# Second and third layer norm applied by ScalarE instead of VectorE

**Profile.** How to read it: one execution, slowest core, us unless ns; L and a number is a source line. 1 busy time by engine, 2 the same in 40 slices (tenths; PEclk the granted TensorE clock), 3 DMA queues, 4 the chain that set the end, 5 groups by cost and what they waited for, 6 DMA issues and landing times. The chain is left out here.

```text
span 233.1 us, 4473 instructions
## 1 busy us (share of the span) xinstructions
PE 195.8 (84%) x1300; PEld 166.6 (71%) x1300; DVE 169.8 (73%) x429; ACT 107.3 (46%) x284; POOL 110.1 (47%) x204
## 2 busy tenths in 40 slices
PE   0698696799797988998899989989576999999875
PEld 0675575578696967786777778767454998898774
DVE  0788679977978888988899887643489748576563
ACT  2354146367284477447645765563534423232200
POOL 3846799989897765586555530011195000000000
PEclk9999999959987999999999999999979999999999
DMA  6590010100100000000000000000000001002021
GB/s 164 119 327 17 18 34 1 38 17 17 37 0 1 0 0 0 0 0 0 0 0 3 0 1 3 0 0 4 0 0 0 3 0 67 0 0 67 0 87 51
DMA packets 4991, 6.28 MB, mean 27 GB/s; under 512 B 761, under 2 KB 4153, under 8 KB 4978
## 3 DMA queue, kind: packets, MB, share of 16 engines
q1 hardware_dynamic: 3794, 3.90, 5.4%
q0 software_dynamic: 768, 1.57, 2.6%
q10 hardware_dynamic: 416, 0.64, 1.1%
HBM read 4.54 MB, written 1.57 MB: 26 GB/s over the span
## 5 line engine op out<-in xcount | busy, mean ns | idle before, releaser
L445 ACT ACTIVATE p<-ps_s,nmax 128x128 f32<-128x128 f32 x96 | 26.6, 376 | 23.2 <-DVE nmax L649 23.2
L353 POOL TENSOR_TENSOR ve<-mv,eps_sb 128x1 f32<-128x1 f32 x48 | 11.1, 232 | 51.8 <-DVE mv L569 51.6
L355 POOL TENSOR_TENSOR rstd<-ve,half_neg 128x1 f32<-128x1 f32 x48 | 28.1, 586 | 3.8
L796 PE MATMUL ps_qkv<-wqkv_hi,x1T 128*128 128x288 f32 x96 | 21.8, 341 | 4.5 <-ACT qkT L497 4.4
L921 PE MATMUL ps_s<-w_parts,hT_hi 128*128 128x384 f32 x72 | 22.0, 359 | 2.3 <-DVE hT_lo L706 1.3
L858 PEld LDWEIGHTS ps_pv<-vaug,pT 128*128 128x128 f32 x192 | 23.5, 192 | 0.1
L858 PE MATMUL ps_pv<-vaug,pT 128*128 128x33 f32 (+1 forms) x192 | 22.9, 270 | 0.0
L580 DVE TENSOR_TENSOR x_parts<-x,x_parts 128x192 fp32r<-128x192 f32 x32 | 15.0, 496 | 9.7 <-ACT x_parts L440 9.7
L574 DVE TENSOR_SCALAR x<-H,mv,rstd 128x192 f32<-128x192 f32 (+1 forms) x32 | 14.6, 458 | 10.2 <-POOL rstd L355 10.2
L796 PEld LDWEIGHTS ps_qkv<-wqkv_hi,x1T 128*128 128x128 f32 x96 | 16.4, 217 | 7.4 <-ACT x1T L490 6.1
L704 DVE CAST hT_hi<-h_act 128x512 fp32r<-128x512 f32 x24 | 11.8, 491 | 12.7 <-PE ps_pv L923 12.7
(11 more groups left out here) (126 smaller groups left out, 491.6 us busy)
## 6 DMA issues: line engine op xcount, KB each, us to landing
w<-in_w_fc SPq DMA_DIRECT2D x1, 1152.0 KB, 5.5
out<-H SPq DMA_DIRECT2D x3, 384.0 KB, 2.6
w<-in_w_proj SPq DMA_DIRECT2D x1, 576.0 KB, 7.0
rows_sb<-in_rows_in SPq DMA_DIRECT2D x1, 480.0 KB, 5.9
out<-H SPq DMA_DIRECT2D x4, 96.0 KB, 1.6
proj_sb<-in_qkv_low_rank ACTq DMA_DIRECT2D x1, 324.0 KB, 5.2
H<-in_tok_table,ids_seg_sb POOLq DMA_INDIRECT x16, 2.8
pos_rope_sb<-in_pos_rope ACTq DMA_DIRECT2D x1, 160.0 KB, 2.4
```

The source lines that it names most:

```text
L355: pool.tensor_tensor(rstd[k][:, :], ve[k][:, :], half_neg[:, :], ALU.pow)\
L445: e = act.activation(p[:, h * T:(h + 1) * T], s_bank[h // 2][:, (h % 2) * T:(h % 2 + 1) * T], ACT.Exp, bias=nmax[:, h:h + 1])
L796: mm = pe.matmul(dst, lhsT(k, rows, part), rhs(k, rows, part), start=(i == 0), stop=(i == len(PARTS) - 1))
```

**Timings so far.**

| | before |
|---|---|
| median of 3 runs | 237.37 us (236.05 to 237.65) |
| profiled execution, time / span | 234.96 us / 233.1 us |
| TensorE matmul busy | 195.8 us, 84% |
| VectorE busy | 169.8 us, 73% |
| ScalarE busy | 107.3 us, 46% |
| GpSimd busy | 110.1 us, 47% |
| mean granted TensorE clock | 0.963 of full speed |

**Reference program.**

```python
def _layernorm(x, axis=-1, eps=1e-05):
    m = jnp.mean(x, axis=axis, keepdims=True)
    v = jnp.var(x, axis=axis, keepdims=True)
    return (x - m) / jnp.sqrt(v + eps)
...
    h = _L0_tok_ref(x, ...)                        # layer norm 0, with gamma and beta
    h = h + _L0_attn_ref(_layernorm(h), ...)       # layer norm 1
    h = h + _L0_ffn_ref(_layernorm(h), ...)        # layer norm 2
```

**Modification.** VectorE no longer applies layer norms 1 and 2. GpSimd makes, behind rstd, shift = mean * rstd * -1. ScalarE, at the head of its step, makes x2 and x1 as Identity(x * rstd + shift) and then the two high parts as before. VectorE's statistics wait for the shift of the row before instead of the normalised row. Layer norm 0 stays on VectorE.

```diff
@@ gpsimd, inv_std(k, b)
                 pool.tensor_tensor(rstd[k][:, :], ve[k][:, :], half_neg[:, :], ALU.pow)\
                     .then_inc(rstd_done[k], 1)
+                if k > 0:
+                    wait_apart(pool, rstd_done[k], b + 1)
+                    pool.tensor_scalar(shift[k][:, :], mv[k][:, 0:1], rstd[k][:, 0:1], -1.0, ALU.mult, ALU.mult)\
+                        .then_inc(shift_done[k], 1)
@@ scalar
+            def normalize_act(k, b, dst, x, done):
+
+                act.wait_ge(shift_done[k], b + 1)
+                act.activation(dst, x, ACT.Identity, bias=shift[k][:, 0:1], scale=rstd[k][:, 0:1]).then_inc(done, 1)
+
@@ scalar, step(t)
                 if is_row(t, LAG_X2):
 
                     b = t - LAG_X2
-                    act.wait_ge(x2_norm, b + 1)
+                    if later(t, LAG_X2):
+                        act.wait_ge(x2_done, b)
+                    normalize_act(2, b, x2[:, :], row(H, b), x2_norm)
+                if is_row(t, -LEAD_LN1):
+
+                    b = t + LEAD_LN1
+                    if later(t, -LEAD_LN1):
+                        act.wait_ge(x1_done, b)
+                    normalize_act(1, b, x1[:, :], row(H, b), x1_norm)
+                if is_row(t, LAG_X2):
+
+                    b = t - LAG_X2
+                    wait_apart(act, x2_norm, b + 1)
                     if later(t, LAG_X2):
                         act.wait_ge(x2T_ps, b)
                     high_part(x2_parts, x2).then_inc(x2_hi, 1)
                 if is_row(t, -LEAD_LN1):
 
                     b = t + LEAD_LN1
-                    act.wait_ge(x1_norm, b + 1)
+                    wait_apart(act, x1_norm, b + 1)
                     if later(t, -LEAD_LN1):
                         act.wait_ge(x1T_ps, b)
                     high_part(x1_parts, x1).then_inc(x1_hi, 1)
@@ vector, step(t)
                     normalize(0, b, row(H, b), row(H, b), norm0_done)
...
-                if is_row(t, LAG_X2):
-
-                    b = t - LAG_X2
-                    normalize(2, b, x2[:, :], row(H, b), x2_norm)
-                if is_row(t, -LEAD_LN1):
-
-                    b = t + LEAD_LN1
-                    normalize(1, b, x1[:, :], row(H, b), x1_norm)
...
                     if later(t, LAG_OW):
-                        dve.wait_ge(x2_norm, b)
+                        dve.wait_ge(shift_done[2], b)
                     layer_stats(2, b, row(H, b))
...
                     if later(t, -LEAD_LN0):
-                        dve.wait_ge(x1_norm, b)
+                        dve.wait_ge(shift_done[1], b)
                     layer_stats(1, b, row(H, b))
```

More of the change, by code:

```diff
@@ L122, in lm_layer @@
         rstd = [sb(f"rstd{k}", [T, 1]) for k in range(3)]
+        shift = [sb(f"shift{k}", [T, 1]) for k in range(3)]
         x1 = sb("x1", [T, D])
@@ L188, in lm_layer @@
         ve_done = [sem(f"ve_done{k}") for k in range(3)]
+        shift_done = [sem(f"shift_done{k}") for k in range(3)]
         bn_done = [sem(f"bn_done{k}") for k in range(3)]
```

**Effect.** Slower: a run takes 3.9% more time than it did.

| | before | after |
|---|---|---|
| median | 236.78 us (4 runs, 236.05 to 237.65) | 245.88 us (4 runs, 244.96 to 247.12) |
| ratio, 95% interval | | 1.0386 (1.032 to 1.0453) |
| profiled execution, time / span | 234.96 / 233.1 us | 247.12 / 245.0 us |
| VectorE busy | 169.8 us, 73% | 158.0 us, 64% |
| ScalarE busy | 107.3 us, 46% | 122.1 us, 50% |

VectorE lost 11.8 us of busy time and the kernel still became 3.9% slower. The two profiled executions lie 12.2 us apart, the medians 9.1 us.

What follows compares the result with a forecast made beforehand. Two nearly equal chains, VectorE's own and one through ScalarE, were taken to close the 7.89 us steady step. Lengthening ScalarE's adds 0.55 us per step, 6 us over eleven, with next to nothing elsewhere: 243.5 us, range 239 to 249.

Steps and rivals of the forecast that it cites:

- Direction and sum: Whole kernel: 0.55 us more per step over eleven steps, 6 us; slower 0.79, within 1% 0.12, faster 0.09.
- The normalisation's price: ScalarE, between x2T copy and high parts: two normalisations take about as much as two high parts, 0.66 us.
- the slack: Steady step: ScalarE's chain is shorter than VectorE's by about 0.3 us only.
- the low parts: VectorE, behind high parts ending at 110.14: last one needs 0.35 to 0.4 us; rope starts near 110.55.
- The shift is in time: GpSimd's added shift causes no wait, since ScalarE reaches the normalisation later than rstd comes.
- Steps with one norm alone: A VectorE operation traded for GpSimd and ScalarE ones in the same chain: near 0, up to 0.3 us worse each.
- The rival, that VectorE's freed time was the limit: Steady steps: VectorE's freed 0.8 us is the limit; eleven steps each shorten 0.3 us, giving 234 us; faster 0.09.
- The feed-forward end: The feed-forward behind the pipeline: untouched by the change.

**Why the prediction was right, and which of its terms were off.**

The main cause is ScalarE's order. It was busy only 46% of the span, but from the exponentials to the high parts (the rounded copies of the normalised rows; VectorE then makes the low parts, the remainders) it ran without a gap, and that stretch lies on the cycle that sets the step. A step is the time from the first rope product of one row to that of the next. Two activations put into the stretch made the steady step 8.57 instead of 7.89 us. Shown: two unused activations of the same kind in the kernel before, with nothing else changed, gave a step of 8.64 us and 1.0279 times its time, 2.8 of the change's 3.9%; the shift on GpSimd, made but not used, gave 1.0062. What is left of the 3.9% is within the intervals of these ratios.

- **Direction and sum.** The forecast was 6 us more, from 0.55 us for each of eleven steps and next to nothing elsewhere. Measured were 9.1 us (236.78 to 245.88 us), with 0.68 us per steady step. The time lay inside the range. But not all of the eleven steps with both norms were of 7.89 us: in the kernel before they took 7.23 to 10.93 us. In the profiled pair, which lies 12 us apart, the eleven grew by 8.0 us together; 1.2 us of that is ScalarE's wait for TensorE in two steps that ran at a granted clock of 0.82 and 0.81, and at full clock in the kernel before.
- **The normalisation's price was mis-sized, and so was the slack.** The forecast took 0.66 us for two, the time of two high-part copies, of which 0.55 us were to reach the step. They held ScalarE for 0.92 us, of which 0.68 us reached it, since the slack was 0.24 and not 0.11 us: two errors that partly cancel. One activation with per-partition scale and shift has a median of 557 ns, one copy of the same 192 columns 402 ns in the kernel before and 352 ns in the kernel after. The Trainium skill (ScalarE: Activation LUTs, "Rules for kernel authors") budgets some 0.3 us for an activation with a bias pointer and 0.83 ns per element, so by it an estimate of 0.46 us each. The trace shows more for one from start to end, with the scale a per-partition operand too; the starts of two in a row lie 0.46 us apart (107.63 and 108.09).
- **A change in the low parts and one in the rope sum cancelled.** The forecast moved the low parts later and kept their length. They took 1.02 instead of 0.65 us, because they now meet GpSimd's shift by beta of a later row; the rope sum (cosine and sine parts added, on VectorE) fell from 0.94 to 0.56 us. The sum of these is -0.01 us, so the step grew by the 0.92 us on ScalarE less the 0.24 us by which the low parts had begun later than the high parts allowed. That they cancel was luck; the forecast had neither.
- **"The shift is in time" was true by 0.13 us only.** In the steady step the shift for x1 ended at 107.96 and ScalarE took it at 108.09. With two copies moved from ScalarE to VectorE the step stayed at 8.56 us, because ScalarE then waited 0.51 us for that shift; with the way to the shift alone shortened, by leaving out the addition of eps on GpSimd, it stayed at 8.55 us; with both it was 8.01 us. The change had lengthened two chains to nearly the same length, and the forecast saw one of them.
- **Steps with one norm alone were not neutral.** The forecast had 0 to 0.3 us each. The last step before the last rope product grew from 6.97 to 7.54 us, and one step at the start from 7.14 to 10.44 us. In the latter ScalarE made the normalisation behind 0.93 us of weight copies, and the low part that followed fell beside GpSimd operations on the weights and took 2.71 us. In the kernel before, that work had met the rope sum of the next step, which took 2.19 us; so the step behind was 1.1 us shorter after. That these two caused the whole of it was read from the trace, not tried.
- **The rival, that VectorE's freed time was the limit, fell.** With both normalisations left out altogether the kernel took 0.994 of its time (0.9892 to 0.9987). There was about 0.6% to win by freeing VectorE.
- **The feed-forward end** took 85 us before and after, as forecast.

**What to carry to other kernels.**

An engine's busy share says little about its room: look for the stretch between two waits where it runs without a gap, and ask whether that stretch lies on the cycle of the step; work moved into it costs its time there less what slack is left, while work taken from the other engine may be worth nothing. Leave the work out in one run to learn the most that moving it can give, and add it unused in another to learn what its new place costs. When relieving one chain changes nothing, look for a second one of the same length before giving up the first.

**What the runs showed of the hardware.**

A VectorE operation that reads two tiles in SBUF and a GpSimd operation beside it held each other up. The rope sum took 0.94 us in the kernel before, where a GpSimd operation had begun 0.07 us ahead of it (103.15 and 103.22 us). In the kernel after it began 0.20 us ahead of the GpSimd operation (110.99 and 111.19 us) and took 0.56 us, and GpSimd's operation took 0.81 instead of 0.59 us. A pair of low parts took 0.63 to 1.02 us in the steps shown, by what GpSimd did beside it, and one undisturbed low part took 0.35 us. The row statistics, with one input, took 0.33 to 0.36 us in the kernels before and after alike. The Trainium skill (SBUF — State Buffer, "SBUF: two separate sides") says that VectorE with two SBUF inputs and GpSimd share a pair of ports, which the one that starts first keeps for its whole instruction; the trace agrees for the rope sum, where the one that began first kept its 0.59 or 0.56 us. One low part does not show it so plainly:

```profile
42.89 0.95 POOL L330 DMA_INDIRECT H<-in_tok_table,ids_seg_sb  x1 [0.30 <-issue]
...
43.33 2.71 DVE L603 TENSOR_TENSOR x_parts<-x,x_parts 128x192 fp32r<-128x192 f32 x1 [2.07 <-ACT x_parts L446]
43.85 1.96 POOL L394 TENSOR_TENSOR w_lo<-w,w_hi 128x384 fp32r<-128x384 f32 x2
```

It began 0.52 us ahead of GpSimd's two operations on the weights, while GpSimd issued a gather, and still ended behind both; why is not shown. In any case a change that moves VectorE's operations in time moves this price from one of them to another.
